# Eight attention heads of width 32: where TensorE makes the row of scores, and where ScalarE copies it

## What was changed

PE makes the rows of heads 0 and 1 before the first head. In head h, behind the second of its four groups, it makes the row of head h + 2; at the head's start it makes none. ScalarE copies row 1 before the first head and row h + 2 at the end of head h's third group. GpSimd makes `sel` of head 1 earlier, ahead of its fills; the place of `select(h + 2)` in its loop stays.

```diff
             def head(h, e, follow):
-                if follow:
-                    rows(h + 1, 1 - e)
                 pe.wait_ge(vneg_ok, h + 1)
                 for n, (a, k) in enumerate(groups):
...
                     mm.then_inc(agg_mm, 1)
+                    if follow == 2 and n == 1:
+                        rows(h + 2, e)
...
             select(0, 0)
+            select(1, 1)
             for e in range(2):
                 pool.memset(neg[e][:, :, N:NP], 0.0).then_inc(pad_ok, 1)
             values(0, 0)
-            select(1, 1)
             masks(0, 0)
...
             negate(0, 0)
+            copy_row(1, 1)
 
             def head(h, e, follow):
                 act.wait_ge(val_ok, h + 1)
                 if follow:
-                    copy_row(h + 1, 1 - e)
                     act.wait_ge(agg_mm, NG * (h + 1))
                     compare(h + 1, 1 - e)
...
                     if follow and n == 2:
                         negate(h + 1, 1 - e)
+                        if follow == 2:
+                            copy_row(h + 2, e)
```

More of the change, by code:

```diff
@@ L1213, in rows @@
                 mm.then_inc(row_mm, 1)
[L1215 to L1218, removed]
+            for e in range(2):
+                pe.wait_ge(sel_ok, e + 1)
+                for q, (a, w) in enumerate(CHV):
+                    mm = pe.matmul(row[e][:, q, 0:w], sel[e][:, :], b.row[:, a:a + w], start=True, stop=True)
+                mm.then_inc(row_mm, 1)
             pe.wait_ge(pad_ok, 2)
             def head(h, e, follow):
-                if follow:
-                    rows(h + 1, 1 - e)
                 pe.wait_ge(vneg_ok, h + 1)
```

## What the kernel has to compute

```python
N, IN_DIM, OUT_DIM = (2048, 256, 256)
H, D = (8, OUT_DIM // 8)
n = x.shape[0]                                   # 1354
Wh = (x @ W.T).reshape(n, H, D)
s_src = jnp.einsum('jhd,d->jh', Wh, a_src)
s_dst = jnp.einsum('ihd,d->ih', Wh, a_dst)
e = jax.nn.leaky_relu(s_dst[:, None, :] + s_src[None, :, :], negative_slope=0.2)
e = jnp.where((adj > 0)[:, :, None], e, -9e15)
attn = jax.nn.softmax(e, axis=1)
h_prime = jnp.einsum('ijh,jhd->ihd', attn, Wh).reshape(n, H * D)
# then batch normalisation over the nodes, relu, and x + the result
```

## Baseline

| what | us |
|---|---|
| time, median of 3 runs (lowest, highest) | 1244.49 (1244.41, 1249.23) |
| the profiled execution: its own time / its span | 1251.63 / 1249.8 |
| PE busy, share of the span | 1059.5, 85% |
| VectorE busy, share of the span | 725.8, 58% |
| first and last matmul of the eight heads' sums (L1238) start at | 1096.5, 1220.2 |
| VectorE's nine masks of a head begin at (heads 4 to 7) | 1146.26, 1161.53, 1177.08, 1192.16 |
| VectorE busy with the nine masks of one head | 13.91 |
| ScalarE starts to copy out groups 1, 2, 3, 4 of one head at | 1151.18, 1154.18, 1157.18, 1159.18 |

### Profiler output for the unedited kernel

One profiled execution on the slowest core, in us unless ns is written; L12 is line 12 of the kernel. 1 busy time (PEld: TensorE's weight loads), 2 busy tenths in 40 slices (PEclk: granted clock), 3 DMA queues, 4 the chain that ended last, 5 costly groups with the idle time before them and its releaser, 6 DMA issues. The chain is left out here.

```text
span 1249.8 us, 19189 instructions
## 1 busy us (share of the span) xinstructions
PE 1059.5 (85%) x7438; PEld 818.9 (66%) x7438; DVE 725.8 (58%) x1191; ACT 397.0 (32%) x686; POOL 211.2 (17%) x152
## 2 busy tenths in 40 slices
PE   4999795999995789797999999999999964478883
PEld 3688643888884368555757677685766743278882
DVE  4463278999984544283225546364564533699954
ACT  4631142323324310332223333323332312444432
POOL 1000002445350000050000000000000020167760
PEclk9799987999997779888799999999999986788887
DMA  7000100000000000101200000000000000000001
GB/s 284 5 1 1 32 4 1 2 0 0 0 2 27 1 0 1 39 1 47 67 1 1 1 0 0 0 0 0 0 0 1 1 2 18 0 2 0 0 2 47
DMA packets 13772, 18.40 MB, mean 15 GB/s; under 512 B 3485, under 2 KB 11576, under 8 KB 13698
## 3 DMA queue, kind: packets, MB, share of 16 engines
q1 hardware_dynamic: 13426, 17.20, 4.1%
q10 hardware_dynamic: 272, 0.26, 0.1%
HBM read 16.07 MB, written 1.39 MB: 14 GB/s over the span
## 5 line engine op out<-in xcount | busy, mean ns | idle before, releaser
L1154 DVE SCALAR_TENSOR_TENSOR gat8h_neg<-gat8h_row,gat_hj,g_AT 128x512 f16<-128x512 f32 (+1 forms) x264 | 163.2, 699 | 12.4 <-ACT gat8h_parts L1134 7.0
L1055 PE MATMUL gat8h_ag<-gat8h_vv,gat8h_neg 128*128 128x260 f16 x968 | 169.3, 275 | 0.0
L1057 PE MATMUL gat8h_ag<-gat8h_vv,g_AT 128*128 128x130 f16 x968 | 167.8, 221 | 0.0
L1901 PE MATMUL steps_sums<-g_AT,ggnns_nm 128*128 128x512 f16 (+1 forms) x660 | 129.0, 354 | 7.7 <-DVE ggnns_nm L2126 4.8
L1928 PE MATMUL steps_gate<-steps_uv,ggnns_gw 128*128 128x512 f32 (+1 forms) x540 | 125.5, 372 | 0.0
L1362 DVE SCALAR_TENSOR_TENSOR gat3h_neg<-gat3h_row,gat_hj,g_AT 128x1354 f16<-128x1354 f32 x72 | 111.2, 1619 | 11.8 <-ACT gat3h_copied L1323 11.7
L1238 PE MATMUL gat3h_ag<-gat3h_vv,gat3h_neg 128*128 128x132 f16 x968 | 101.6, 233 | 17.2 <-POOL gat3h_neg L1283 13.0
L1238 PEld LDWEIGHTS gat3h_ag<-gat3h_vv,gat3h_neg 128*128 128x128 f16 x968 | 96.3, 105 | 21.7 <-POOL gat3h_neg L1283 14.1
L1901 PEld LDWEIGHTS steps_sums<-g_AT,ggnns_nm 128*128 128x128 f16 x660 | 63.4, 98 | 70.7 <-DVE ggnns_nm L2126 5.9
L1055 PEld LDWEIGHTS gat8h_ag<-gat8h_vv,gat8h_neg 128*128 128x128 f16 x968 | 94.7, 98 | 19.7 <-issue 2.9
L1644 POOL TENSOR_TENSOR g_x<-g_x,l_mb 128x256 f32<-128x256 f32 x22 | 22.8, 1068 | 496.9 <-issue 420.2
(11 more groups left out here) (336 smaller groups left out, 1683.2 us busy)
## 6 DMA issues: line engine op xcount, KB each, us to landing
cos_space<-in_adj_dram SPq DMA_DIRECT2D x6, 677.0 KB, 16.2
cos_early<-in_adj_dram SPq DMA_DIRECT2D x4, 677.0 KB, 11.5
out_dram<-g_x SPq DMA_DIRECT2D x5, 256.0 KB
g_x<-in_x_dram SPq DMA_DIRECT2D x2, 512.0 KB, 5.5
l_mw<-in_L_lin_dram SPq DMA_DIRECT2D x2, 512.0 KB, 4.0
gates_wst<-in_r_WT_dram SPq DMA_DIRECT2D x1, 768.0 KB
gates_wst<-in_z_WT_dram SPq DMA_DIRECT2D x1, 768.0 KB
gates_wst<-in_h_WT_dram SPq DMA_DIRECT2D x1, 768.0 KB
```

What stands on the lines that cost most here:

```text
L1055: pe.matmul(out, neg[e % MB][c][:, t, off:off + 128], vv[e][:, t, 0:4, :], start=t == 0, stop=False)
L1057: mm = pe.matmul(out[:, 2 * V1:4 * V1], g.AT[:, t, (a + i) * 128:(a + i + 1) * 128], vv[e][:, t, 4:6, :], start=False, stop=t == NT - 1)
L1154: dve.scalar_tensor_tensor(out=neg[e % MB][c][:, t, :], in0=row[c][:, :, :].rearrange("p q i -> p (q i)")[:, 0:wd], scalar=hj[:, t, bass.d ...
L1901: mm = pe.matmul(sums[number[("sum", c, m)] % 2][:, 0:w], nm[p][:, t, f * 128:(f + 1) * 128], adj[:, t, a:a + w], start=t + p == 0, stop=t ...
```

## Timing with the edit

The kernel now needs 1.4% more time.

| | before | changed |
|---|---|---|
| time, median (lowest, highest) | 1245.14 us (1244.41, 1249.23) | 1263.09 us (1262.24, 1265.74) |
| ratio, 95% interval | | 1.0136 (1.0108 to 1.0164) |
| the profiled execution: its own time / its span | 1251.63 / 1249.8 | 1263.83 / 1262.0 |

The change makes the kernel slower by 18 us. The two profiled spans lie only 12.2 us apart; why is part of what follows.

What follows compares the result with a forecast made beforehand. PE's work plus its stop for `sel` was to set each head: 11.0 + 0.9 + 3.35 = 15.3 us, with the clock's loss 16.8 to 16.9. That is 1.5 more in six heads, 9 us: 1253.5 us, range 1246 to 1262.

Steps and rivals of the forecast that it cites:

- The stop: PE, behind group 2 in each of heads 0 to 5, would stop 3.35 us for `sel` of head h + 2.
- The old wait goes: At a head's start PE's wait for GpSimd's masks, about 1.9 us, would go: masks end 8.8 us after group 2, blocks 9.3.
- VectorE doesn't bind: VectorE's masks, starting 0.5 us after a head's end, would need 14.4 us in all and not set the pace.
- The head's new length: Sums 11.0, row 0.9 and stop 3.35 make 15.3 us; with 1.5 to 1.6 for the clock, 16.8 to 16.9.
- the old head's length: Heads before the change were taken at 15.3 us each, including about 1.9 waiting and some 1.5 lost to the clock.
- 1.5 more in six heads, 9 us: Heads 0 to 5 would each take 1.5 us longer than the old 15.3, 9 us in all.
- The worse case: A doubled loss of clock in the heads would bring the kernel to 1262 us.
- head 6 stays as it is: Heads 6 and 7 would keep their old length, since their masks still hang on `high`.

## Afterwards

### Why the prediction was right in its cause and wrong in its size

The main cause of the slowdown is that PE (TensorE), in the middle of each of heads 0 to 5, waits 3.4 us for `sel` of the head after next, the operand of its row of scores (20.4 us in all), where before it had waited up to 1.9 us at a head's start, and that the clock falls behind every one of these stops. GpSimd makes that `sel` only behind the residue of the next head's values. The residue hangs on ScalarE's `high`, and this on the group of sums that PE has just finished. Adding this wait alone to the old kernel gave 1264.97 us, against 1263.09 with the change; taking it away from the changed one, by making `sel` one head earlier, gave 1245.26, where the old kernel has 1245 to 1247.

- **The stop.** The prediction had said that PE would stop 3.35 us behind group 2 in six heads, by the chain `high`, residue, `sel`. Right: 3.40, six times.
- **The old wait goes.** It had said that PE would no longer wait for GpSimd's two masks at a head's start. Right: that wait was 13.0 us in all before, and is not among the waits after.
- **VectorE doesn't bind.** Right for heads 1 to 5: VectorE stood idle for about 3 us in each of them, its nine masks taking 13.91. In head 7, which follows the short head 6, PE did wait 2.7 us for VectorE's masks.
- **The head's new length.** It had said 16.8 to 16.9 us, of which 1.5 to 1.6 for the clock at half behind the stop. Measured 16.99 on average. With the stop filled by matmuls whose results are overwritten the clock never fell in these heads, a head took 15.58 and the kernel 1255.66. So the clock's part is 1.4, and the rest, taken as 15.3, was 15.6.
- **The step that failed: the old head's length, and with it "1.5 more in six heads, 9 us".** The prediction took the old pace as 15.3 us, with some 1.5 lost to the clock in every old head, and so counted the loss of clock as equal on both sides. But 15.3 was the pace of those heads of one execution in which the clock fell. A head of the old kernel without a fall takes 14.04: one of five (heads 1 to 5) in that execution, three of five in a second one. With the old wait filled by such matmuls the clock didn't fall in heads 1 to 6, and these took 14.0 to 14.6. That the profiled execution had taken 1251.63 us where the median was 1244.49 was to be seen beforehand and wasn't used. The old wait of about 1.9 us brings the clock down in some heads; the new stop did so behind all of heads 0 to 5. So against a head without a fall the change costs 3.0 us (16.99 less 14.04): 1.5 by the wait of 3.4 us in place of one of up to 1.9, and 1.4 by the clock.
- **The worse case.** It had named 1262 us, close to the measured time, for a doubled loss of clock. That it came close was luck: the clock fell once in each of these heads, as in the old heads with a fall. What had been too small was the difference from the old kernel.

The sum by parts, from the ends of heads in the traces of two executions of the kernel before and one of the changed one:

| stretch, us | before, first trace | before, second trace | changed | more than first / second |
|---|---|---|---|---|
| VectorE's first mask to end of head 0 | 26.20 | 26.79 | 32.78 | 6.6 / 6.0 |
| heads 1 to 5 | 75.61 | 72.91 | 84.97 | 9.4 / 12.1 |
| head 6 | 15.55 | 15.57 | 10.72 | -4.8 / -4.9 |
| head 7 | 14.99 | 14.98 | 15.43 | 0.4 / 0.5 |
| together | 132.35 | 130.25 | 143.90 | 11.6 / 13.7 |

The prediction had counted head 0 as a head like the others, and said that head 6 stays as it is. In fact head 0 pays 6.0 to 6.6 (the stop of 3.4, the row's 0.9, which PE had made there while it waited anyway, and a fall of the clock) and head 6 gives 4.8 back (no row, no wait, no fall at its start). The prediction's own argument reaches head 6 too: head 5 still has the stop, so that GpSimd's masks for head 6 were ready at 1203.86 us, before head 5 ended at 1206.40. Heads 0 and 6 together come to 1.2 to 1.8 us, about what the prediction counted for one head.

The measured 18 us are more than either trace shows. Were all of heads 1 to 6 of the old kernel without a fall, 14.04 each, the changed one would be longer by 84.97 - 70.20 = 14.8 in heads 1 to 5, by 6.0 to 6.6 in head 0 and 0.4 in head 7, and shorter by 3.3 in head 6: an estimate of 18 us. That fits the median, but an execution of the old kernel as short as its median was not traced. The untraced ones bear the estimate out in part. Of the 28 executions of the old kernel timed beside the experiments, the 16 with a mean granted clock of 0.909 to 0.911 took 1243.53 to 1247.43 us and the 12 with 0.904 to 0.908 took 1246.84 to 1252.54; both traced ones (0.904 and 0.908) are of the second kind. So the long executions are those with more time at half clock. That the difference lies in these eight heads is still argued and not shown, since the mean is over the whole execution.

On the clock, the Trainium skill, page "TensorE: Matmul & The Clock Gate", section "What's actually happening", says that a gate in front of the array passes half of the pulses when the engine has been idle and all of them when it has been busy, 1.2 or 2.4 GHz. The traces agree: the granted clock is 0.50 or 1.00, and stretches between are those in which it changes. The page adds that the monitor runs free of the kernel's start, so that the same kernel can meet it differently from run to run. By that rule the old kernel's short wait meets it well in one head and badly in another; the two traces (one and three of heads 1 to 5 at 14.04) agree with it, and don't prove it.

### What to carry to other kernels

When an operation is moved from the end of a cycle to its middle, look at what makes its operand: here the producer's own queue had that operand behind work that hangs on the very group just finished, so that a hidden wait became one on the critical path. Hand the operand over one round earlier together with the move. And before a pace is taken from a profile, compare the profiled execution's time with the median, and look whether all rounds of the loop are equally long: if they aren't, the difference has a cause that the change may turn from sometimes into always.

### What the runs showed of the hardware that was not expected

- A stop of 1.46 us on PE, behind 34 matmuls that kept it busy, had a fall of the clock behind it in all of heads 0 to 5, and so had one of 3.40. Behind the waits of the kernel before, up to 1.9 us in heads 1 to 6, the clock fell in some heads and not in others. The first of these lines is from head 3 of the kernel's first trace, where the granted clock was 0.50 from 1147 to 1150 us; the second is from head 1 of its second trace, where it stayed at 1.00:

```profile
1147.66 0.29 PE L1238 MATMUL gat3h_ag<-gat3h_vv,gat3h_neg 128*128 128x132 f16 x1 [1.94 <-POOL gat3h_neg L1283]
1117.40 0.23 PE L1238 MATMUL gat3h_ag<-gat3h_vv,gat3h_neg 128*128 128x132 f16 x1 [1.95 <-POOL gat3h_neg L1283]
```

  The length of a stop alone doesn't tell whether the clock falls.
- A fall lasted about 3.4 us in the stretches shown and cost a head of the changed kernel 1.4 us.
- 34 matmuls of 132 columns that follow each other, with a weight load of 98 ns each, took 2.12 us from the first's start to the last's end, about 0.06 us each.
